# Last graph attention: softmax weights from factors kept in the gathered rows, and all eight weighted rows of a step summed by TensorE

## The edit

The leaky ReLU of a sum is a maximum, and so exp(leaky(el + er)) is the larger of two products, exp(el) times exp(er) and exp(0.2 el) times exp(0.2 er), each up to a factor that belongs to the target alone. `prepare` now computes the two source factors of every head and writes them into the row, which grows from 264 to 288 numbers: each head's 32 values and a constant one, 16 factors, 8 scores. The factors are relative to an upper bound of the scores, from the norms of the weight columns. Scores further than 60 below it are cut to zero and left to another pass (a band) over all edges; the number of bands is worked out on the chip from that bound. In a step VectorE multiplies the 16 factors, takes the maximum, and multiplies the rows with it, the one included, so that the denominator is column 33 of each head. TensorE adds all eight rows of every step into one total per tile. ScalarE has no part in a step. At a tile's end numerator and denominator are added to those of earlier bands.

```diff
 # prepare: bound, source factors, cut
+ch(dve.tensor_tensor(squares[:, :, :], w[:, :, width:width + H], w[:, :, width:width + H], ALU.mult))
...
+ch(dve.tensor_reduce(edge[:, 3:4], ps[:, 7, 0:H], AX, ALU.max))
+ch(dve.tensor_scalar(bands_f[:, :], edge[:, 3:4], 2.0 / powers.SPAN, 1.0, ALU.mult, ALU.add))
...
+act.activation(turn_rows(i, VW, VW + H), turn_rows(i, PW, PW + H), ACT.Exp, bias=edge[:, 0:1])
+act.activation(turn_rows(i, VW + H, PW), turn_rows(i, PW, PW + H), ACT.Exp, bias=edge[:, 1:2], scale=SLOPE).then_inc(raised, 1)
...
+pool.wait_ge(cut, t // U + 1)
 # attention, VectorE, a step
-ch(dve.tensor_tensor(e[:, 0:SLOTS, :], buffer(o)[:, :, D:RW], er, ALU.add))
-ch(dve.scalar_tensor_tensor(e[:, 0:SLOTS, :], e[:, 0:SLOTS, :], SLOPE, e[:, 0:SLOTS, :], ALU.mult, ALU.max))
-ch(dve.tensor_reduce(top[:, :], e[:, :, :].rearrange("p s h -> p h s"), AX, ALU.max))
-ch(dve.tensor_tensor(d[:, :, :], e[:, :, :], top[:, :].unsqueeze(1).broadcast_to([P, SLOTS + 1, H]), ALU.subtract))
-ch.add(dve.tensor_copy(rows_now[:, 0:SLOTS, :, DH], weight))
-ch.add(dve.tensor_tensor(rows_now[:, 0:SLOTS, :, 0:DH], buffer(o)[:, :, 0:D].rearrange("p s (h d) -> p s h d", h=H),
-                         weight.unsqueeze(3).broadcast_to([P, SLOTS, H, DH]), ALU.mult))
-ch(dve.tensor_tensor(rows_now[:, 0:SLOTS - ADDED, :, :], rows_now[:, 0:SLOTS - ADDED, :, :], rows_now[:, ADDED:SLOTS, :, :], ALU.add))
+ch(dve.tensor_tensor(q[:, :, :], buffer(o)[:, :, VW:PW], mine, ALU.mult))
+ch(dve.tensor_tensor(p[:, :, :], q[:, :, 0:H], q[:, :, H:2 * H], ALU.max))
+ch(dve.tensor_tensor(rows_now, buffer(o)[:, :, 0:VW].rearrange("p s (h d) -> p s h d", h=H),
+                     p[:, :, :].unsqueeze(3).broadcast_to([P, SLOTS, H, DH + 1]), ALU.mult))
 # ScalarE, a step: all of it goes
-act.activation(older_of(o), d[:, SLOTS, :], ACT.Exp).then_inc(aged, 1)
-act.activation(p, d[:, :, :], ACT.Exp).then_inc(exped, 1)
-for k in range(H):
-    ins = act.activation(weighed_rows(o)[:, SLOTS, k, :], totals(o - 1)[:, k * (DH + 1):(k + 1) * (DH + 1)],
-                         ACT.Copy, scale=older_of(o)[:, k:k + 1])
 # TensorE, a step
-for k in range(ADDED):
-    ins = pe.matmul(totals(o), c.ident[:, :], rows_now[:, k, :, :].rearrange("p h d -> p (h d)"),
-                    start=(k == 0), stop=opening and k == ADDED - 1)
+for k in range(SLOTS):
+    ins = pe.matmul(totals(t), c.ident[:, :], rows_now[:, k, :, :].rearrange("p h d -> p (h d)"),
+                    start=opening and k == 0, stop=closing and k == SLOTS - 1, skip_group_check=True)
 # VectorE, a tile's end
-ch(dve.tensor_scalar(rden[:, :], sums_now[:, :, DH], tiny, None, ALU.add))
+ch.add(dve.tensor_tensor(den_now[:, :], sums_now[:, :, DH], scale, ALU.mult))
+ch(dve.tensor_tensor(by_head(flat[:, :]), sums_now[:, :, 0:DH], spread(scale, DH), ALU.mult))
+ch.add(dve.tensor_tensor(num_of, num_of, flat[:, :], ALU.add))
+ch(dve.tensor_tensor(den_of, den_of, den_now[:, :], ALU.add))
 # every engine's tiles lie in a loop over the bands
+ch(dve.memset(c.xt[:, :], 0.0))
+with dve.Fori(0, bands) as b:
```

More of the change, by code:

```diff
@@ L857, in prepare @@
 def prepare(nc, c, name, src, weights, width, norm=True, bias=None, attend=None, transposed=False,
-            hidden=None, rows=None, own=None, xn_rows=False, scores=None, neighbours=None, keep_xt=False, add=False, ready=None, lead=False, place=None, kept_rows=None, keep_xn=False, row_bias=None, rectify=False, plus=None, xn_to=None, ahead=None, extremes=None):
+            hidden=None, rows=None, own=None, xn_rows=False, scores=None, neighbours=None, keep_xt=False, add=False, ready=None, lead=False, place=None, kept_rows=None, keep_xn=False, row_bias=None, rectify=False, plus=None, xn_to=None, ahead=None, extremes=None, powers=None):
     NB = c.NT // U
@@ L864, in prepare @@
     row_out = D if xn_rows else width + H + (H if place is not None else 0)
+    if powers is not None:
+        DH, VW = width // H, width + H
+        PW = VW + 2 * H
+        row_width = PW + H
     by_vector = row_bias is not None
@@ L891, in prepare @@
         ps = c.psum
+        if powers is not None:
+            edge = powers.edge
+            squares, bands_f, nobody = sb("squares", [P, KT, H]), sb("bands_f", [P, 1]), sb("nobody", [1, row_width])
+            squared, norm_in, bounded, edged, edges_in = (sem(n) for n in ("squared", "norm_in", "bounded", "edged", "edges_in"))
+            raised, cut, blank, blank_in = (sem(n) for n in ("raised", "cut", "blank", "blank_in"))
+            turn_rows = lambda i, lo, hi: out_rows[:, i * U:(i + 1) * U, lo:hi]
         def xn_of(i, j):
@@ L938, in _ @@
                         ahead.load(sp)
+                if powers is not None:
+                    sp.wait_ge(blank, 1)
+                    sp.dma_start(rows[c.N:c.N + 1, :], nobody[:, :]).then_inc(blank_in, 16)
+                    sp.wait_ge(blank_in, 16)
                 if own is not None and place is None:
@@ L992, in weigh @@
                                                      prod[:, :].rearrange("p (h d) -> p h d", h=H), AX, ALU.add))
+                    if powers is not None:
+                        ch(dve.tensor_tensor(squares[:, :, :], w[:, :, width:width + H], w[:, :, width:width + H], ALU.mult))
+                        dve.sem_inc(squared, 1)
                     if transposed:
@@ L999, in weigh, with longest, edges, cuts @@
                     dve.sem_inc(weighed, 1)
+                def longest():
+                    dve.wait_ge(norm_in, 1)
+                    ch(dve.tensor_reduce(edge[:, 3:4], ps[:, 7, 0:H], AX, ALU.max))
+                    dve.sem_inc(bounded, 1)
+                def edges():
+                    dve.wait_ge(edged, 1)
+                    ch.add(dve.tensor_scalar(edge[:, 0:1], edge[:, 3:4], -1.0, None, ALU.mult))
+                    ch.add(dve.tensor_scalar(edge[:, 1:2], edge[:, 3:4], -SLOPE, None, ALU.mult))
+                    ch.add(dve.tensor_scalar(edge[:, 2:3], edge[:, 3:4], -powers.SPAN, None, ALU.add))
+                    ch(dve.tensor_scalar(bands_f[:, :], edge[:, 3:4], 2.0 / powers.SPAN, 1.0, ALU.mult, ALU.add))
+                    dve.sem_inc(edges_in, 1)
+                    ch(dve.tensor_copy(powers.bands_i[:, :], bands_f[:, :]))
+                    ch(dve.tensor_copy(powers.left[:, :], powers.bands_i[:, :]))
+                def cuts(i):
+                    dve.wait_ge(raised, i + 1)
+                    for at in (VW, VW + H):
+                        ch.add(dve.scalar_tensor_tensor(turn_rows(i, at, at + H), turn_rows(i, PW, PW + H), edge[:, 2:3], turn_rows(i, at, at + H),
+                                                        ALU.is_gt, ALU.mult))
+                    ch.join()
+                    dve.sem_inc(cut, 1)
                 def take(i):
@@ L1004, in take @@
                         dve.wait_ge(evacuated if copied_rows else multiplied, t + 1)
+                        if powers is not None:
+                            ch.add(dve.tensor_copy(out_rows[:, t, PW:PW + H], ps[:, 3 + j, width:width + H]))
                         if by_vector:
@@ L1031, in _ @@
                     ch.add(dve.memset(kept_rows[:, :].rearrange("p (t w) -> p t w", w=row_width)[:, :, row_width - 1:row_width], 1.0))
+                if powers is not None:
+                    ch(dve.memset(nobody[:, :], 0.0))
+                    dve.sem_inc(blank, 1)
                 if norm:
                     normalise(0)
+                if powers is not None:
+                    ch.add(dve.memset(out_rows[:, :, 0:VW].rearrange("p t (h d) -> p t h d", h=H)[:, :, :, DH:DH + 1], 1.0))
                 weigh()
+                if powers is not None:
+                    longest()
                 if norm:
                     normalise(1)
+                if powers is not None:
+                    edges()
                 for i in range(NB):
@@ L1039, in _ @@
                         normalise(i + 2)
+                    if powers is not None and i:
+                        cuts(i - 1)
                     if vector_reads:
                         take(i)
+                if powers is not None:
+                    cuts(NB - 1)
             @block.tensor
@@ L1081, in products @@
                             free(i, j)
+                            if powers is not None and i == 0 and j == U - 1:
+                                pe.wait_ge(bounded, 1)
                             for k in range(KT):
@@ L1087, in _ @@
                 transposes(0)
+                if powers is not None:
+                    pe.wait_ge(squared, 1)
+                    for k in range(KT):
+                        ins = pe.matmul(ps[:, 7, 0:H], c.ones[:, :], squares[:, k, :], start=(k == 0), stop=(k == KT - 1))
+                    ins.then_inc(norm_in, 1)
                 if transposed:
@@ L1143, in _ @@
                     products_out(i)
+                    if powers is not None:
+                        raises(i)
             @block.gpsimd
@@ L1150, in _ @@
```

(204 more changed lines are left out.)

152 lines of the change are left out of this document (73 added, 79 removed).

## The program it belongs to

```python
hp = layernorm(x) @ W                       # 3125 x 256, as 8 heads of 32
el, er = (hp * att_src).sum(-1), (hp * att_dst).sum(-1)   # 3125 x 8 each
e = leaky_relu(el[src] + er[dst], 0.2)
w = exp(e - segment_max(e, dst)[dst])
x = x + relu(segment_sum(w * hp[src], dst) / segment_sum(w, dst) + bias)
x = x + experts(layernorm(x))               # layernorm(x) plus the two best of 8 experts of 256-256-256, gelu
```

## Baseline

| | |
|---|---|
| time, median of 3 runs | 5011.81 us (5007.93 to 5014.72) |
| profiled execution, span | 5004.7 us |
| TensorE matmul busy | 3154.4 us, 63% |
| VectorE busy | 3072.0 us, 61% |
| ScalarE busy | 1801.8 us, 36% |
| GpSimd busy | 1953.4 us, 39% |
| rows gathered by the last attention | 832 indirect transfers, 909.3 us of GpSimd |

### Its profile

One profiled execution on the slowest core, in us unless ns is written; L12 is line 12 of the kernel. 1 busy time (PEld: TensorE's weight loads), 2 busy tenths in 40 slices (PEclk: granted clock), 3 DMA queues, 4 the chain that ended last, 5 costly groups with the idle time before them and its releaser, 6 DMA issues. The chain is left out here.

```text
span 5004.7 us, 72580 instructions
## 1 busy us (share of the span) xinstructions
PE 3154.4 (63%) x16499; PEld 2329.9 (47%) x16500; DVE 3072.0 (61%) x7378; ACT 1801.8 (36%) x3688; POOL 1953.4 (39%) x1879
## 2 busy tenths in 40 slices
PE   0531065698798695377844799768244566666667
PEld 0431055586686584355632344456223344444445
DVE  8887687687688656244537754542456666666663
ACT  0143043476575121144421544322123443433332
POOL 1136400200200251677732000036377776766651
PEclk9999999899898697588977899889667788888889
DMA  1412244552552323211225454422443333333340
GB/s 33 78 20 45 19 169 197 182 158 83 192 157 82 115 65 107 93 37 37 42 58 201 148 174 159 155 82 66 142 99 98 98 95 84 92 85 86 80 73 22
DMA packets 316390, 501.29 MB, mean 100 GB/s; under 512 B 142854, under 2 KB 230989, under 8 KB 314152
## 3 DMA queue, kind: packets, MB, share of 16 engines
q1 hardware_dynamic: 188710, 259.82, 16.5%
q0 software_dynamic: 83376, 189.53, 14.8%
q10 hardware_dynamic: 44114, 50.05, 2.9%
HBM read 366.97 MB, written 137.50 MB: 101 GB/s over the span
## 5 line engine op out<-in xcount | busy, mean ns | idle before, releaser
L2399 POOL DMA_INDIRECT l3a_got<-rows,l3a_idx x832 | 909.3, 1093 | 372.1 <-issue 251.6
L2488 PE MATMUL ps<-l3a_v,ident 128*128 x1016 | 381.4, 539 | 514.6 <-DVEq L2631 513.0
L1660 PE MATMUL ps<-l0a_all_rows,l0a_w 128*128 128x257 f32 x2500 | 558.4, 384 | 40.8 <-DVE l0a_w L1769 39.7
L2488 PEld LDWEIGHTS ps<-l3a_v,ident 128*128 128x128 f32 x1016 | 257.6, 265 | 620.6 <-issue 565.4
L1660 PEld LDWEIGHTS ps<-l0a_all_rows,l0a_w 128*128 128x128 f32 x2500 | 472.9, 191 | 127.0 <-issue 57.4
L2070 PE MATMUL ps<-l2a_table,l2a_count 128*128 128x512 bf16 x1875 | 409.3, 381 | 38.2 <-ACT l2a_count L1995 38.2
L2861 POOL DMA_INDIRECT l1a_got<-rows,l1a_idx x336 | 335.6, 999 | 117.4 <-issue 117.4
L2434 ACT ACTIVATE l3a_v<-ps,l3a_older x816 | 186.1, 290 | 408.3 <-PE ps L2493 347.2
L2070 PEld LDWEIGHTS ps<-l2a_table,l2a_count 128*128 128x128 bf16 x1875 | 184.0, 98 | 263.8 <-issue 46.1
L2624 DVE TENSOR_TENSOR l3a_v<-l3a_got,ps 128x2048 f32 x127 | 290.5, 2287 | 1.1 <-issue 1.1
L2884 PE MATMUL ps<-xt,l1w_w 128*128 x640 | 194.6, 460 | 119.4 <-ACT l1a_h L2939 74.4
(11 more groups left out here) (1017 smaller groups left out, 6643.3 us busy)
## 6 DMA issues: line engine op xcount, KB each, us to landing
l0a_held<-counts SPq DMA_DIRECT2D x130, 640.0 KB
counts<-count_held SPq DMA_DIRECT2D x13, 3200.0 KB
l2a_held<-counts SPq DMA_DIRECT2D x65, 640.0 KB, 3.8
l3a_got<-rows,l3a_idx POOLq DMA_INDIRECT x832
l_y<-l1a_y_sb ACTq DMA_DIRECT2D x20, 640.0 KB, 3.2
l2a_table<-rows SPq DMA_DIRECT2D x16, 640.0 KB, 5.2
l2a_state<-l1a_fresh ACTq DMA_DIRECT2D x1, 9984.0 KB
l2a_seen<-l2a_state POOLq DMA_DIRECT2D x12, 768.0 KB, 6.0
```

The lines of the kernel that those rows point to most:

```text
L1660: ins = pe.matmul(sums_of(n, k, D + 1), w[:, at, k * P:(k + 1) * P], all_rows[:, at, 1:RW], start=(at == 0), stop=(at == HI - 1))
L2399: pool.indirect_dma_start(out=got[:, at:at + RW], out_offset=None, in_=rows[:, :], in_offset=bass.IndirectOffsetOnAxis(ap=idx[:, a, k:k + ...
L2488: ins = pe.matmul(totals(o), c.ident[:, :], rows_now[:, k, :, :].rearrange("p h d -> p (h d)"), start=(k == 0), stop=opening and k == ADDE ...
```

## On the chip

Change in run time: +0.38%.

The changed kernel takes 5031.64 us (median of 7, 5019.56 to 5040.73) against 5011.81 us (7 runs, 5007.93 to 5020.21): ratio 1.0038, 95% interval 1.0024 to 1.0051. It is slower by 0.4%, where 4915 us was forecast.

A forecast was written before the change was run, and what follows sets the result against it. GpSimd's gathers, with TensorE sharing the limit, were taken to bound the last attention: gathers from 1281 to about 1170 us (-110), about 15 us added, 130 us of experts unchanged, giving 4915 us, range 4860 to 4985.

The forecast's parts named there:

- GpSimd paces the stage: Last attention, first gather near 3590 us to last near 4870: GpSimd issues 832 gathers; 120.4 us waiting for VectorE partly goes.
- An undisturbed gather costs 1.30 us with its gap: Last attention: 832 gathers need at least 1082 us; the stretch takes about 1281 and shrinks to about 1170 (-110).
- VectorE sheds some 250 us: The 127 steps of the last attention: an estimated 250 us less VectorE work, 160 of them the addition.
- TensorE's sums cost between 35 and 305 us more: Last attention: TensorE goes to 2032 instructions, about +305 us at 375 ns each, only about +35 at 242 ns.
- TensorE shares the limit: Last attention, per tile of 33 gathers: 39 to 46 us of TensorE against 43 us of GpSimd.
- the full 305 us at TensorE's low clock: Last attention, strongest way to a slower kernel: +305 us where TensorE waits anyway, about 5080 us; slower by over 0.2%: 0.07.
- About 15 us of preparation and start of the stage: Preparation's bound, powers and cuts, clearing the numerator, wider rows and the end of the band add about 15 us.
- one band: Last attention: the score bound was taken to give one band.
- The 130 us behind the last gather stay: After the last attention's last gather: 130 us of experts, taken to stay.

## Afterwards

### Why the prediction was wrong

A faster kernel of 4915 us was forecast, and it took 5031.6 us. The main cause: the change moved the step's weights, 64 numbers per partition, from PSUM to SBUF (the lines that place them are not among those of the diff above), and so VectorE's product, 127 times 2.36 us, came to read both inputs from SBUF, and gathers that GpSimd starts inside such an instruction are held up until it ends. In the changed kernel 127 of the 128 gathers that started inside a product took over 1.10 us, 2.65 us in the median; in the kernel before none of 206 did, the longest 1.01 us. The 832 gathers went from 909.3 to 1038.3 us of GpSimd. With the weights put back in PSUM and nothing else changed, they took 840.8 us and the kernel 4868.8 us instead of 5031.6, where the kernel before, timed beside it, took 5008.2 us. The kernel before with its weights moved to SBUF slowed from 5008.2 to 5088.3 us by the same mechanism, its gathers from 909.3 to 1063.1 us. The Trainium skill, "SBUF — State Buffer", section "Who interferes with whom", says that a VectorE instruction with two SBUF inputs contends with a GpSimd instruction that reads SBUF, and that with one SBUF input, outside the fast modes, it doesn't; the traces agree with both (2.04 to 3.12 us for gathers started inside the SBUF product, 1.00 us inside the PSUM one). The same section of the Trainium skill tells of a probe in which such an instruction did not stall transfers, and infers as the reason that it takes only the read side while descriptor generation needs the write side. The gathers here are held up, and the measurement decides. They read their indices from SBUF; that this read is what waits is not shown, as no run moved the indices.

Point by point:

- *GpSimd paces the stage, and VectorE freeing buffers costs it 120 us of waiting, most of which goes.* This held, though the waiting went down to the 15.0 us before the first gather in part because the gathers themselves had become slower: with the weights in PSUM another 27.9 us of it remain.
- *An undisturbed gather costs 1.30 us with its gap, so 832 shrink from 1281 to about 1170 us.* This is the step that failed. The floor is right: 0.999 us and the gap of 0.30. But the sum let gathers stay at 1.093 us or better (909.3 us and 251.6 us of gaps leave only 9 us of the 1170), and gave the change's own effect on them no term. That mean above the 1.00 us of a normal gather was already a cost with a cause, 909.3 - 832 x 0.999 = 78.1 us; in the changed kernel it is 1038.3 - 831.2 = 207.1 us. First to last gather went from 1270.7 to 1290.3 us, 19.6 more, where 110 less was forecast.
- *VectorE sheds some 250 us.* From the first gather to the end of the kernel its busy time fell by 212.6 us (831.0 to 618.4), somewhat less. The addition with two SBUF inputs did go, and it had held up GpSimd too. What was overlooked is that the product of the same diff turned into another such instruction, almost twice as long. Time saved on VectorE counted for nothing: VectorE then waited 395.6 us for gathered rows.
- *TensorE's sums cost between 35 and 305 us more, and TensorE shares the limit.* The cost was inside the range: 601.5 us against 381.4 + 75.4 for both groups before, 144.7 more. It set nothing here: with half of the sums left out the kernel took 5032.2 us. So the one way to a slower kernel that the prediction named, the full 305 us at TensorE's low clock (5080 us), is not what happened. With the weights in PSUM the product's waiting for TensorE rises from 23.0 to 94.7 us, and still the kernel comes out at 4868.8 us, 46 us below the forecast: its gathers take 68.5 us less than those of the kernel before, where the sum had kept them at their old mean.
- *About 15 us of preparation and start of the stage, and one band.* 17.2 us were measured from the last unchanged instruction to the first gather, and 832 gathers are those of one band. *The 130 us behind the last gather stay:* 133.1 became 119.1.

### What to carry to other kernels

When a change touches where an operand lies, look at both inputs of every VectorE instruction beside GpSimd's transfers: a small tensor in PSUM, here 64 numbers per partition, can keep a long product out of GpSimd's way. If GpSimd's gathers pace a stage, compare the mean of one with its median; here the difference times the count was time that VectorE's instructions held, and the timeline around a long one named the holder. Take that figure before counting what a faster VectorE or fewer instructions would bring.

### What the runs showed of the hardware

A gather is held up only if it starts inside a VectorE instruction with both inputs in SBUF; it then ends about 0.87 us after that instruction. In the timelines of all six kernels every gather of over 1.10 us started so, 9 to 45 of them in each kernel inside shorter ones, most at the end of a tile. The 112 gathers of the changed kernel that were under way when a product began took at most 1.10 us. Of 651 gathers that started inside a product with its weights in PSUM (206 in the kernel before, 230 and 215 in the two changed ones), none took over 1.01 us. The excess of gather time over 832 times 0.999 us is worked out from the rows above:

| kernel | long VectorE instructions of a step with both inputs in SBUF | excess of the gathers | time |
|---|---|---|---|
| before | addition 1.26 us | 78.1 us | 5008.2 us |
| before, weights in SBUF | product 2.29 and addition 1.26 us | 231.9 us | 5088.3 us |
| changed | product 2.36 us | 207.1 us | 5031.6 us |
| changed, half the sums | product 2.36 us | 204.4 us | 5032.2 us |
| changed, weights in PSUM | none, only shorter ones | 9.6 us | 4868.8 us |
| changed, weights in PSUM, addition back | addition 1.26 us | 71.5 us | 4951.4 us |

The excess grows faster than the held time: 127 additions of 1.26 us cost 0.49 us each (71.5 - 9.6 over 127), 127 products of 2.36 us cost 1.56 us each. With a gather starting every 1.30 us, the short instruction catches at most one, with little left to wait (116 gathers started inside the 127 additions); the long one catches one nearly every time (128 in 127 products) and keeps it 1.53 us longer on average.

TensorE's work grew by less than its instructions: 2032 took 601.5 us, 296 ns each, where 1016 took 386.8 us, 381 ns each, in the run with half of the sums. The granted clock of the window 4500 to 4700 us was 0.87 against 0.78 in that run:

```profile
4500.00:4700.00 200.00, 133.38 (x426) 89.93 (x425) 100.12 (x189) 20.10 (x28) 161.30 (x128) 0.78 0.35 94
```

The pace of the gathers was the same in both, 128 in 200 us. With the sums doubled TensorE thus ran at the higher of its two levels, 2.4 instead of 1.2 GHz, for more of the time. By the two granted clocks that makes about a factor of 1.12 (an estimate, 0.87 over 0.78) of the 1.29 between 381 and 296 ns; what makes the rest was not taken apart. In the changed kernel the sums ran at 226 ns each in a long stretch without a gap (10.84 us for 48, granted clock 1.00) and at 380 ns after a wait of 6.70 us (granted clock 0.62):

```profile
4307.27 6.08 PE L2593 MATMUL ps<-l3a_v,ident 128*128 x16 [6.70 <-DVEq L2767]
...
4320.51 10.84 PE L2593 MATMUL ps<-l3a_v,ident 128*128 x48
```
